# Between two attentions of one core: second projection's weights, norm statistics, banks and order of batches changed

**Trace summary.** One profiled execution on the slowest core, in us unless ns is written; L12 is line 12 of the kernel. 1 busy time (PEld: TensorE's weight loads), 2 busy tenths in 40 slices (PEclk: granted clock), 3 DMA queues, 4 the chain that ended last, 5 costly groups with the idle time before them and its releaser, 6 DMA issues.

```text
span 1292.5 us, 14696 instructions
## 1 busy us (share of the span) xinstructions
PE 1087.5 (84%) x5484; PEld 627.2 (49%) x5484; DVE 833.1 (64%) x1246; ACT 646.8 (50%) x793; POOL 472.8 (37%) x224
## 2 busy tenths in 40 slices
PE   2557989989989989999999656888888888867998
PEld 2545545545545545544544554642322323326888
DVE  5655686787777787787664464588888887616000
ACT  2443545545545544554543143147778776835233
POOL 3121766767666667667668010040000000003300
PEclk8578999999999999999999878569999999977999
DMA  5934111211211111211210004701211111000000
GB/s 136 133 84 129 33 46 36 58 42 40 57 41 38 53 49 31 60 41 36 56 25 17 9 10 156 268 1 47 64 38 63 48 39 38 7 25 1 25 13 13
DMA packets 45314, 68.10 MB, mean 53 GB/s; under 512 B 11238, under 2 KB 32041, under 8 KB 45017
## 3 DMA queue, kind: packets, MB, share of 16 engines
q1 hardware_dynamic: 32700, 60.89, 17.7%
q10 hardware_dynamic: 12544, 6.29, 1.7%
HBM read 26.15 MB, written 20.45 MB: 36 GB/s over the span
## 4 chain that ended last, share of the span: by engine, by line
PE 63%; DVE 23%; ACT 5%; issue 4%; DMA 2%; SPq 2%; ACTq 0%; POOL 0%; DVEq 0%; POOLq 0%
PE PS L1231 13%; PE PS L1182 7%; PE PS L1364 7%; PE PS L1318 6%; DVE MC L903 6%; DVE MC L1001 5%; PE PS L1216 5%; PE PS L1157 5%; PE PS L1217 4%; PE PS L1470 4%; DVE RQ L916 3%; PE PS L1433 3%; DVE STAT L821 2%; PE PS L1306 2%; PE PS L1281 2%
## 5 line engine op out<-in xcount | busy, mean ns | idle before, releaser
L556 POOL TENSOR_TENSOR PA<-PA 128x1024 f32<-128x1024 f32 x144 | 341.9, 2374 | 101.5 <-ACT PA L695 91.5
L903 DVE TENSOR_REDUCE MC<-PS 128x1 f32<-128x1024 f32 x192 | 233.4, 1216 | 135.3 <-PE PS L1182 134.6
L695 ACT ACTIVATE PA<-PS 128x1024 f32<-128x1024 f32 x192 | 196.7, 1026 | 180.0 <-PE PS L1217 180.0
L1001 DVE TENSOR_REDUCE MC<-PS 128x1 f32<-128x512 f32 x384 | 239.7, 683 | 52.8 <-PE PS L1318 52.8
L748 ACT ACTIVATE PA<-PS 128x1024 f32<-128x1024 f32 x192 | 194.0, 1024 | 63.1 <-PE PS L1350 61.0
L1231 PE MATMUL PS<-PA,V 128*64 128x512 f32 x768 | 186.2, 605 | 0.4 <-ACT DRO L677 0.3
L1318 PE MATMUL PS<-QK 64*128 64x512 f32 x384 | 145.4, 490 | 36.4 <-DVE MC L1001 27.1
L1216 PE MATMUL PS<-QK 128*128 128x512 f32 x384 | 161.0, 419 | 0.2 <-ACT QK L670 0.2
L1182 PE MATMUL PS<-QK 128*128 128x512 f32 x384 | 128.3, 415 | 37.0 <-DVE MC L903 37.0
L1217 PE MATMUL PS<-QK 128*128 128x512 f32 x384 | 152.1, 396 | 0.0
L519 POOL COPY BIG<-BIG 128x256 f32<-128x256 f32 x12 | 4.8, 402 | 401.0 <-ACT BIG L629 401.0
(11 more groups left out here) (158 smaller groups left out, 1384.2 us busy)
## 6 DMA issues: line engine op xcount, KB each, us to landing
QK<-QK SPq DMA_DIRECT2D x48, 256.0 KB, 2.9
VD<-BIG ACTq DMA_DIRECT2D x16, 384.0 KB, 3.1
V<-VD SPq DMA_DIRECT2D x12, 512.0 KB, 3.9
DRO<-RQ SPq DMA_DIRECT2D x192, 32.0 KB, 1.8
QK<-QI SPq DMA_DIRECT2D x12, 512.0 KB, 3.7
QK<-KI SPq DMA_DIRECT2D x12, 512.0 KB, 4.7
KI<-PA SPq DMA_DIRECT2D x12, 384.0 KB, 7.7
QI<-QK SPq DMA_DIRECT2D x6, 384.0 KB, 6.9
```

The source lines that it names most:

```text
L556: nc.gpsimd.tensor_tensor(psum_of(u), prob(g), psum_of(u), ALU.add).then_inc(psum_step, 1)
L695: nc.scalar.activation(prob(g).rearrange("p (x n) -> p x n", x=2), slot(k), ACT.Exp, scale=D1 ** -0.5)\
L903: nc.vector.tensor_reduce(MC[:, u % 2, i:i + 1], B1, AX.XY, ALU.max, negate=True).then_inc(rowmax, 1)
L1001: nc.vector.tensor_reduce(MC2[:, n % 2, i, e, hh:hh + 1], PS[:, (2 * w + e) % 3, :], AX.X, ALU.max)\
```

**Starting point.**

- median of three runs: 1292.0 us (1291.39 to 1293.07)
- profiled execution, its own time: 1294.35 us
- its span: 1292.5 us
- mean granted clock of TensorE: 0.928
- PE busy: 1087.5 us (84%)
- VectorE busy: 833.1 us (64%)
- ScalarE busy: 646.8 us (50%)
- GpSimd busy: 472.8 us (37%)

**Reference program.**

```python
h = tok(x)                                # conv + layer norm, B=2, S=1024, C=192
h = h + attn(_layernorm(h))               # 12 heads of 64, output projection proj_w
h = h + ffn(_layernorm(h))                # below

def ffn(x):                               # one batch is "large", the other "small"
    nl = _ln(x[:B2], n1l_g, n1l_b)
    ns = _ln(x[B2:], n1s_g, n1s_b)
    qkv = (xp @ w_qkv).reshape(B2, N, 3, H, 16)       # in both branches
    a = softmax(q @ k.T * 16 ** -0.5)
    o = (a @ v) @ w_proj + b_proj
    ...
    x = x + attn_out
    return x + mlp(_ln(x))
```

**Modification.**

- The weights `W2R` are loaded to another place as soon as the first attention's products are done, and GpSimd splits them instead of VectorE.
- The two layer norms use one set of statistics, of `HT`: with variance v, the second norm's is v(1 + eps) + eps^2 before the root. `NT` is made from `HT` directly, in 4 items instead of 8, and GpSimd makes `Y`, in 16 instructions, after its other work on the transposes.
- The projection rotates through six banks instead of two.
- For the last unit GpSimd adds only the first four exponentials; TensorE sums these and the other four tiles over partitions, before the projection starts.
- The q and k tiles of the first batch start after two of the four groups; the fourth group's transpose stands between them. The first batch's eight v tiles follow. Eight q and k tiles of the second batch and its v tiles go between the first score tiles. The load of the first pair waits for two stored pairs instead of four.

```diff
...
-        W2R = BIG[:, 9408:9408 + 6 * C]
+        W2R = PA[:, 0:6 * C]
         W2h = QK[:, 6 * S:6 * S + 6 * C]
...
         LS = [LL] + [PA[:, i * S:(i + 1) * S].bitcast(F32R) for i in (1, 3, 5)]
+        Q2J = [("Q", n) for n in range(8)] + [("V", t) for t in range(KB)] + [("Q", n) for n in range(8, 16)] + \
+            [("V", t) for t in range(KB, TB)]
+        Q2_NO = {key: k for k, key in enumerate(Q2J)}
         M2 = [(m, b) for b in range(B) for m in (0, 2, 1, 3)]
...
             return at[:, (2 * (g % 2) + c) * HALF:(2 * (g % 2) + c + 1) * HALF]
+        def q2_bank(n):
+            return PS[0:MROW, n % 4 + (4 if n >= 8 else 0), :]
+        def proj_bank(t):
+            return PS[:, (0, 1, 4, 5, 6, 7, 0, 1, 4, 5, 6, 7, 0, 1, 2, 3)[t], 0:C]
...
-        LN = [(HT, HT, 1e-12), (HT, NT[0], 1e-5), (HT, Y, 1e-5), (Y, NT[1], 1e-5), (Y, NT[2], 1e-5)]
+        LN = [(HT, HT, 1e-12), (HT, NT[0], 1e-5), (HT, Y, 1e-5), (HT, NT[1], 1e-5), (Y, NT[2], 1e-5)]
         DOUBLE = [(0, 0), (0, 1), (1, 0), (0, 2), (1, 1), (0, 3), (1, 2), (1, 3)]
-        ITEMS = [[(j, g) for j, g in DOUBLE], [(2 + j, g) for j, g in DOUBLE], [(4, g) for g in range(4)]]
-        ITEM0 = [0, 8, 16]
+        ITEMS = [[(j, g) for j, g in DOUBLE], [(3, g) for g in range(4)], [(4, g) for g in range(4)]]
+        ITEM0 = [0, 8, 12]
         ITEM0X = [0, 4, 8]
-        TAKE = [{4: [0], 6: [1], 7: [2, 3]}, {4: [0], 6: [1], 7: [2, 3]}, {1: [0], 2: [1], 3: [2, 3]}]
+        TAKE = [{4: [0], 6: [1], 7: [2, 3]}, {1: [0], 2: [1], 3: [2]}, {1: [0], 2: [1], 3: [2, 3]}]
...
         D_AT = 4
+        LAST = 4
...
             spread_rec(NU - 1)
-            wait_normed(sp, 1, 3, 3)
+            sp.wait_ge(pv_done, KB * NU)
+            sp.wait_ge(aux_ready, len(AUXJ))
             sp.dma_start(W2R, a["w2qkv"]).then_inc(w_loaded, 16)
...
-            for n, (m, b) in enumerate(M2):
-                sp.wait_ge(q2_high, 2 * n + 2)
+            def store_parts(n):
+                m, b = M2[n]
+                sp.wait_ge(q2_high, Q2_NO["Q", 2 * n + 1] + 1)
                 sp.wait_ge(q2_low, 2 * n + 2)
...
                         .then_inc(q2_stored[n % 4], 16)
-                if n == 3:
-                    sp.wait_ge(img_init, 32)
-                    for i in range(4):
-                        sp.wait_ge(q2_stored[i], 48)
-                    for u in range(3):
-                        load_pair(u)
+            sp.wait_ge(img_init, 32)
+            for n in range(3):
+                store_parts(n)
+            for i in range(2):
+                sp.wait_ge(q2_stored[i], 48)
+            load_pair(0)
+            store_parts(3)
+            for u in range(1, 3):
+                load_pair(u)
+            for n in range(4, 8):
+                store_parts(n)
             for i in range(4):
...
             for u in range(NU):
-                for i in range(1, KB):
+                for i in range(1, KB if u < NU - 1 else LAST):
                     pool.wait_ge(exp1_done, KB * u + i + 1)
...
-            wait_normed(pool, 1, 2, 0)
-            pool.wait_ge(psum_step, 7 * NU)
+            pool.wait_ge(ring1_ready, len(RING1))
+            pool.wait_ge(w_loaded, 16)
+            for i in range(2):
+                new, old = w2_parts(W2h, 3 * C * i), w2_parts(W2R, 3 * C * i)
+                for part in range(2):
+                    nc.gpsimd.tensor_copy(new[part], old[part]).then_inc(w2_high, 1)
+            pool.wait_ge(w2_high, 4)
+            for i in range(2):
+                low, raw, new = w2_parts(W2l[i], 0), w2_parts(W2R, 3 * C * i), w2_parts(W2h.bitcast(F32), 3 * C * i)
+                for part in range(2):
+                    nc.gpsimd.tensor_tensor(low[part], raw[part], new[part], ALU.subtract).then_inc(w2_done, 1)
             x_work(1, 3)
+            pool.wait_ge(rs_ready, 12)
+            for t in range(TB):
+                nc.gpsimd.tensor_scalar(Y[:, t, :], HT[:, t, :], MV[:, 3, t, 0:1], RS[:, 2, t:t + 1], ALU.subtract, ALU.mult)\
+                    .then_inc(y_normed, 1)
+            pool.wait_ge(y_normed, TB)
             pool.wait_ge(tr_done, 8)
...
                     act.wait_ge(var_ready, ITEM0[stage] + k + 1)
-                    sd = SD[:, j, 4 * g:4 * g + 4]
+                    sd = SD[:, 2:4, 4 * g:4 * g + 4] if j == 3 else SD[:, j, 4 * g:4 * g + 4]
                     nc.scalar.activation(sd, sd, ACT.Sqrt).then_inc(std_ready, 1)
...
-            for n, (m, b) in enumerate(M2):
-                for hh in range(2):
-                    act.wait_ge(q2_ready, 2 * n + hh + 1)
-                    if hh == 0 and n >= 4:
-                        act.wait_ge(q2_stored[n % 4], 48)
-                    nc.scalar.activation(HS[n % 4][0:MROW, HALF * hh:HALF * hh + HALF], PS[0:MROW, (2 * n + hh) % 4, :],
-                                         ACT.Identity, scale=0.25 if m < 2 else 1.0).then_inc(q2_high, 1)
-            for t in range(TB):
-                act.wait_ge(q2_ready, 16 + t + 1)
+            act.wait_ge(w2_done, 4)
+            def part_high(n):
+                m, _ = M2[n // 2]
+                act.wait_ge(q2_ready, Q2_NO["Q", n] + 1)
+                if n % 2 == 0 and n >= 8:
+                    act.wait_ge(q2_stored[n // 2 % 4], 48)
+                nc.scalar.activation(HS[n // 2 % 4][0:MROW, HALF * (n % 2):HALF * (n % 2) + HALF], q2_bank(n),
+                                     ACT.Identity, scale=0.25 if m < 2 else 1.0).then_inc(q2_high, 1)
+            def copy_v2(t):
+                act.wait_ge(q2_ready, Q2_NO["V", t] + 1)
                 nc.scalar.activation(V2[:, t // KB, t % KB, :, 0:D2],
...
                     .then_inc(q2_high, 1)
+            for kind, n in Q2J:
+                if kind == "Q":
+                    part_high(n)
+                    if n == 3:
+                        x_parts(1, 3)
+                else:
+                    copy_v2(n)
             for i in range(4):
...
                     dve.wait_ge(dve_step, cnt[0])
-                    nc.vector.tensor_scalar(SD[:, j, 4 * g:4 * g + 4], MV[:, j, 4 * g:4 * g + 4, 1], eps, None, ALU.add)\
+                    sd, var = SD[:, :, 4 * g:4 * g + 4], MV[:, j, 4 * g:4 * g + 4, 1]
+                    if j == 3:
+                        note(nc.vector.tensor_scalar(sd[:, 2], var, eps, None, ALU.add))
+                        nc.vector.tensor_scalar(sd[:, 3], var, 1.0 + eps, eps * eps, ALU.mult, ALU.add).then_inc(var_ready, 1)
+                        dve.wait_ge(dve_step, cnt[0])
+                        return
+                    nc.vector.tensor_scalar(sd[:, j], var, eps, None, ALU.add)\
                         .then_inc(var_ready, 1)
...
                     dve.wait_ge(std_ready, ITEM0[stage] + k + 1)
-                    link(nc.vector.reciprocal(RS[:, j, cols], SD[:, j, cols]))
+                    of = slice(2, 4) if j == 3 else j
+                    link(nc.vector.reciprocal(RS[:, of, cols], SD[:, of, cols]))
                     nc.vector.scalar_tensor_tensor(out=NB[:, j, cols], in0=MV[:, j, cols, 0], scalar=-1.0, in1=RS[:, j, cols],
...
             def before1(j, g):
-                if (j, g) == (2, 1):
+                if (j, g) == (3, 1):
                     recip(NU - 1)
                     outputs(NU - 1)
-                if j == 2:
-                    for t in range(4 * g, 4 * g + 4):
-                        dve.wait_ge(proj_ready, t + 2)
-                        note_used(nc.vector.tensor_tensor(HT[:, t, :], PS[:, t % 2, 0:C], HT[:, t, :], ALU.add))
-                    dve.wait_ge(proj_used, used[0])
-                else:
-                    wait_normed(dve, 1, 2, g)
+                for t in range(4 * g, 4 * g + 4):
+                    dve.wait_ge(proj_ready, t + 2)
+                    note_used(nc.vector.tensor_tensor(HT[:, t, :], proj_bank(t), HT[:, t, :], ALU.add))
+                dve.wait_ge(proj_used, used[0])
...
             layer_norms(1, before1)
-            dve.wait_ge(w_loaded, 16)
-            for i in range(2):
-                new, old = w2_parts(W2h, 3 * C * i), w2_parts(W2R, 3 * C * i)
-                for part in range(2):
-                    link(nc.vector.tensor_copy(new[part], old[part]))
-            for i in range(2):
-                low, raw, new = w2_parts(W2l[i], 0), w2_parts(W2R, 3 * C * i), w2_parts(W2h.bitcast(F32), 3 * C * i)
-                for part in range(2):
-                    ins = nc.vector.tensor_tensor(low[part], raw[part], new[part], ALU.subtract)
-                ins.then_inc(w2_done, 1)
-            for n, (m, b) in enumerate(M2):
-                for hh in range(2):
-                    dve.wait_ge(q2_high, 2 * n + hh + 1)
-                    if hh == 0 and n >= 4:
-                        dve.wait_ge(q2_stored[n % 4], 48)
-                    s = slice(HALF * hh, HALF * hh + HALF)
-                    nc.vector.scalar_tensor_tensor(out=LS[n % 4][0:MROW, s], in0=PS[0:MROW, (2 * n + hh) % 4, :],
```

(95 more changed lines are left out.)

**Forecast.** Between the attentions the kernel was taken as bound by latency, with no engine full. Projection and the path to the first q tile (17 us together), stores and loads (6) and first scores (3) sum to 26 us: 1266 us, range 1255 to 1279.

**After the run.** New time over old: 0.9771, so faster.

The changed kernel takes 1262.6 us (median of four runs, 1261.31 to 1266.86) against 1291.7 us for the kernel before beside it: a ratio of 0.9771, with a 95% interval of 0.9751 to 0.9792. It is faster by 29 us.

The account below looks back on a forecast made before the run.

Parts of the forecast that it names:

- Projection: Projection's last two groups, 10.05 us each: with six banks 8.4 us, so the last block is added about 4 us earlier.
- From the last block to the first q tile: Last block's sum to first q tile, 25.4 us before: shorter weights, norm and transpose path takes 12 us, saving 13 us.
- Extra sums over partitions against the shorter wait for GpSimd: Around the projection: the extra sums take about what the shorter wait on GpSimd returns.
- Stores and loads: First q tile to first score tile, 29.4 us before: load waits for two stored pairs; about 23 us, 6 us saved.
- the strongest way to a slower kernel: First score tile: GpSimd's Y delays it some 25 us, q tiles add 7, half clock throughout; about 1297 us; slower 0.03.
- First scores: First eight score jobs, now with q tiles: TensorE busier before them, so a higher clock saves 3 us.

**Why the prediction was right, and where its sum was wrong.**

The kernel went from 1291.7 to 1262.6 us; 1266 had been forecast, in a range of 1255 to 1279. The main cause of the gain: the chain of single steps between the two attentions got 31.6 us shorter, at nearly unchanged busy time. It is counted from VectorE's reciprocal for the last unit but one of the first attention to the first job that carries rows of maxima into the second. Nearly half of it (14.8 us) lies between the projection's last product and the first q tile, where the split of the weights left VectorE, statistics were halved, and the split of two groups was enough to start. The parts were also taken back one at a time. At that job of rows of maxima the weights' split on VectorE cost 9.4 us, all four groups first 3.9 us, two banks (with one change in VectorE's order that they need) 3.4 us, and the second set of statistics 3.1 us. Moving v tiles instead of q tiles between the first score tiles cost 7.2 us. These don't add up to the whole, since some parts stand in for one another. No run takes back the earlier load of the first pair, or the last unit's sums over partitions, by itself.

- **Projection, forecast 4 us.** The forecast had 10.05 us for a group of four blocks with two banks against 8.4 us with six, and so the last block added to `HT` about 4 us earlier. The last product ended 9.5 us earlier, and the last block was added 5.7 us earlier (51.6 instead of 57.3 us after the reciprocal), so this term was too small. The waits that it counted were there: behind the last unit's outputs ten blocks took 27.7 us before, 4.6 us of them in waits for VectorE. But it missed that two more blocks would run ahead while the last unit's outputs are awaited, which is worth 3.8 us (eight blocks behind them took 18.3 us, ten took 22.1 us in a run with two banks), and about 1 us less busy time in those ten. It also put the waits down to the banks alone. Six banks with doubled statistics do remove them (last product 0.15 us later than in the changed kernel), but two banks with merged statistics remove them as well (ten blocks in 22.1 us, last product 4.2 us later). And it missed that VectorE would add the last four blocks late: in its order of work the first group's split stands ahead of them, for which it was idle 5.51 us.
- **From the last block to the first q tile, forecast 13 us.** Counted as the forecast did, from the last block's sum, this stretch went from 25.4 to 6.8 us, by 18.6 us; counted from the last product, by 14.8. The term was too small as well, with the right causes: with the split of the weights back on VectorE the first q tile came 7.3 us later, with all four groups ahead of it 7.5 us, with two sets of statistics 4.4 us. Both stretches together had been forecast at 17 us and gave 24.3.
- **Extra sums over partitions against the shorter wait for GpSimd, forecast even.** The traces agree. Behind the same reciprocal the first product after the last unit's outputs started 29.2 us later in both kernels. The last unit's own reciprocal starts 19.7 us after the one before it in the changed kernel (698.73, 718.41) and 19.3 us before (700.14, 719.44). It stands behind the first group's statistics on VectorE in both, so neither the earlier sums nor GpSimd's four saved additions reach it.
- **Stores and loads, forecast 6 us, measured 2.1.** Too large, since another wait ended this stretch: the one for GpSimd, which the forecast had named only as the strongest way to a slower kernel. GpSimd made `Y` in 16 instructions, 15.9 us, ahead of the constant for v, and the first score tile started when that was set, at 784.42 us. With the constant set first, the tile waited for the load of its pair and came 2.6 us earlier, and the stretch was 4.8 us shorter than before. The way to a slower kernel was thus true in kind, but cost 2.6 us instead of some 25, since the pair's load hid the rest.
- **First scores, forecast 3 us by a higher clock, measured 5.2.** The clock was the reason: granted 0.50 from 812 to 850 us before, 0.89 from 784.4 to 799 us and 0.90 from there to 819 us after. But the forecast's reason for it (a busier TensorE ahead) isn't what the runs show. The changed kernel had a gap of 11.1 us ahead of the first score tile, the kernel before one of 9.1 us. With v tiles instead of q tiles behind the same gap the clock stayed at 0.50, and rows of maxima came 7.2 us later. What stands between the score tiles decided it.

The forecast's terms add up to 26 us, the measured ones to 31.6: 7.3 us more up to the first q tile and 2.2 us more in the first scores, 3.9 us less in the stores and loads. The median moved by 29 us. That it lies so near the forecast is in part luck, as errors of both signs went into it.

**What to carry to other kernels.**

In a stretch where every engine waits for another, write down the marks of the chain and ask of each engine what stands ahead of the step that the next one needs. Off-path work given to an idle engine is free only behind the constants and small steps that others wait for: put those first. The same holds for an engine's own order, where a step that is ready can stand behind one that waits. More buffers and less work per buffer replace one another, so price each with the other already in place. And after a gap, what TensorE is given first can set its clock for the whole stretch.

**What the runs showed of the hardware.**

A TensorE that shows no idle time isn't always granted its full clock. Behind a gap, v tiles (five matmuls of 192 columns, 128x128 weights) between scores of 64 rows by 512 columns left the granted clock at 0.50, the 1.2 GHz level, with PE busy for 14.00 of 14 us. With q tiles (five matmuls of 512 columns, 128x96 weights) between them, and the same busy share, it was 0.92 and 0.95 on average, so mostly the 2.4 GHz level. Once it was up, the same v tiles between scores ran at 1.00 in the changed kernel, and when no tiles were left between the scores it was 0.50 again. These are its windows, with v tiles and then almost only with scores; the columns are the length, the busy time (and count) of PE, PEld, DVE, ACT and POOL, the granted clock, the DMA share, and GB/s:

```profile
805.00:810.00 5.00, 5.00 (x31) 3.63 (x30) 5.00 (x9) 1.33 (x4) 0.00 (x0) 1.00 0.55 175
815.00:820.00 5.00, 4.96 (x16) 2.70 (x15) 4.82 (x9) 0.04 (x1) 4.92 (x2) 0.50 0.00 0
```

The Trainium skill, in "TensorE: Matmul & The Clock Gate", Part 1, says that activity releases the throttle and that the chip sets the clock by how busy the array has been. By that rule the busy v tiles too should have raised it; the runs with v tiles behind the gap differ, and the measurement decides. The runs changed columns, weights and the load of each at once, so which of them counts stays open.

GpSimd took 0.99 us for a tensor_scalar on 128x192 (15.90 us for 16), where VectorE takes 0.33 (0.66 us for two). And it slows some of VectorE's instructions while it works. These are lines of VectorE's timeline in the changed kernel, first under the weights' split on GpSimd (729.35 to 735.0 us), then nine microseconds later:

```profile
731.74 1.00 DVE L887 SCALAR_TENSOR_TENSOR NB<-MV,RS 128x4 f32<-128x4 f32 x1
732.66 1.91 DVE L855 TENSOR_SCALAR BIG<-HT,MV,RS 128x192 f32<-128x192 f32 x2
...
740.88 0.16 DVE L887 SCALAR_TENSOR_TENSOR NB<-MV,RS 128x4 f32<-128x4 f32 x1
740.96 0.66 DVE L855 TENSOR_SCALAR BIG<-HT,MV,RS 128x192 f32<-128x192 f32 x2
```

In the kernel that differs only in having this split on VectorE, later, GpSimd is idle at that time, and the same two steps for the same group took their short times:

```profile
731.19 0.16 DVE L877 SCALAR_TENSOR_TENSOR NB<-MV,RS 128x4 f32<-128x4 f32 x1
731.27 0.66 DVE L845 TENSOR_SCALAR BIG<-HT,MV,RS 128x192 f32<-128x192 f32 x2
```

So it is GpSimd's work that slows them. Not every instruction is slowed: the four BATCH_NORM_STATS2 took 1.14 us and the 128x8 reciprocal 0.20 us in both kernels. Here it cost nothing, since TensorE was busy with blocks in other banks: the projection's last product ended 47.5 us after the reciprocal with the split on GpSimd and 47.6 us without. By what the two engines get in each other's way, the runs don't show.
